# A routed expert layer: w3's product as three products of rounded halves, its rests made on VectorE, and buffers moved to other homes

### Which function is being tuned?

```python
h = einsum('bld,ed->ble', patches, tok_W) + tok_b           # 768 -> 256
q, k, v = h * sign(bv_q), h * sign(bv_k), h * sign(bv_v)    # 16 heads of 16
attn = where(causal, sigmoid(4 * (q @ k.T) * 16 ** -0.5), 0)
h = layernorm(h + attn @ v)
# mixture of experts on h: E = 8, top 2, hidden 352
scores = softmax(h @ gate_w.T); idx = top_k(scores + gate_b, 2); rw = scores at idx
expert(x, w1, b1, w3, b3, w2, b2) = silu((x @ w1 + b1) * (x @ w3 + b3)) @ w2 + b2
y = sum over the 2 chosen of rw * expert_e(h);  z = expert(h, sw1, ..., sb2)   # shared expert
out = layernorm(h + y + z)
```

### Which lines change?

In the 18 steps of one expert w3's product becomes three float32r products as w1's is; the 4 mixed steps keep plain float32 and now load their own expert's w3 from memory as well (mix_w3[0]). ScalarE makes w3_hi in 16 pieces (8 in attention tiles 6 to 13, 8 between the shared expert's units), VectorE makes all 16 pieces of w3_lo: 8 in attention tiles 7 to 14, and 8 between shared gates and routing tables. To find room, the shared result goes into resid (no acc), its first six tiles are stored to memory and brought back after the last mixed step, hsT, the pair tables, x_lo and x_hi have other places, and ScalarE makes the 12 diagonals of routing weights in steps 20 and 21 (before: steps 0 to 3).

```diff
@@ SP
+            for t in range(SF):
+                sp.wait_ge(y_ready, t + 1)
+                sp.dma_start(shared_dram[t * P:(t + 1) * P, :], resid[:, t, :]).then_inc(shared_stored, 16)
...
-                for at, w, x in ((mix_w1[:, 0], w1, own), (mix_w1[:, 1], w1, e), (mix_w3, w3, e)):
+                for at, w, x in ((mix_w1[:, 0], w1, own), (mix_w1[:, 1], w1, e), (mix_w3[0], w3, own), (mix_w3[1], w3, e)):
...
+            sp.wait_ge(mm1_done, MIX_POS[-1] + 1)
+            sp.dma_start(resid[:, 0:SF, :], shared_dram.rearrange("(t p) d -> p t d", p=P)).then_inc(shared_back, 16)
@@ ACT
+            def round_w3(i):
+                act.wait_ge(w3_loaded[i // C], 16)
+                if i >= C * W3_EARLY:
+                    act.wait_ge(zT_ready, NA)
+                at = slice(i * HID, (i + 1) * HID)
+                nc.scalar.activation(w3_hi[:, at], w3s[:, at], ACT.Copy).then_inc(w3_hi_ready, 1)
...
+                if W3_TILE <= t < W3_TILE + C * W3_EARLY:
+                    round_w3(t - W3_TILE)
...
             for i in range(3, UNITS - 1):
+                for j in range(C):
+                    if i - 3 < E - W3_EARLY:
+                        round_w3(C * (W3_EARLY + i - 3) + j)
                 shared_up1(i)
                 shared_silu(i - 1)
...
             silu(0, 0)
-            diagonals(0)
             keep_hidT(0, 0)
             silu(1, 1)
-            diagonals(1)
             for r in range(2, LOOP0):
                 step(r, r % 2)
-                diagonals(r)
-            for j in range(LOOP0, len(SUMMED)):
-                diagonals(j)
...
             for r in range(LOOP1, R):
                 step(r, r % 2)
+                for j in range((r - LOOP1) * 3, (r - LOOP1 + 1) * 3):
+                    diagonals(j)
             keep_hidT(R - 1, (R - 1) % 2)
@@ DVE
+            def rest_of_w3(i):
+                at = slice(i * HID, (i + 1) * HID)
+                dve.wait_ge(w3_hi_ready, i + 1)
+                v.tensor_tensor(w3_lo[:, at], w3s[:, at], w3_hi[:, at], ALU.subtract).then_inc(w3_lo_ready, 1)
...
                 residual(t)
...
+                if W3_TILE < t <= W3_TILE + C * W3_EARLY:
+                    rest_of_w3(t - W3_TILE - 1)
...
             find_slots()
+            rest_of_w3(8)
+            rest_of_w3(9)
             shared_gate(4)
             positions(0)
             positions(1)
+            rest_of_w3(10)
+            rest_of_w3(11)
             shared_gate(5)
+            rest_of_w3(12)
+            rest_of_w3(13)
             weigh()
             keep_shared(0)
             find_tokens()
             shared_gate(6)
             find_experts()
+            rest_of_w3(14)
+            rest_of_w3(15)
             keep_shared(1)
@@ PE, up()
-                for c in range(C):
-                    mm(ps_lo[:, u * 2 + 1, 0:HID], xT[:, u, c * P:(c + 1) * P],
-                       w3s[:, c, bass.ds(e * HID, HID)], start=(c == 0), stop=(c == C - 1))
                 pe.wait_ge(x_hi_ready, r + 1)
+                pairs = ((0, w1_hi, w1_lo), (1, w3_hi, w3_lo))
                 for c in range(C):
-                    mm(ps_lo[:, u * 2, 0:HID], x_hi[:, u, c * P:(c + 1) * P],
-                       w1_lo[:, bass.ds(e * C * HID + c * HID, HID)], start=(c == 0), stop=False)
-                    mm(ps_lo[:, u * 2, 0:HID], x_hi[:, u, c * P:(c + 1) * P],
-                       w1_hi[:, bass.ds(e * C * HID + c * HID, HID)], start=False, stop=False)
+                    for bank, hi, lo in pairs:
+                        at = bass.ds(e * C * HID + c * HID, HID)
+                        mm(ps_lo[:, u * 2 + bank, 0:HID], x_hi[:, u, c * P:(c + 1) * P], lo[:, at],
+                           start=(c == 0), stop=False)
+                        mm(ps_lo[:, u * 2 + bank, 0:HID], x_hi[:, u, c * P:(c + 1) * P], hi[:, at],
+                           start=False, stop=False)
                 pe.wait_ge(x_lo_ready, r + 1)
                 for c in range(C):
-                    last = mm(ps_lo[:, u * 2, 0:HID], x_lo[:, u, c * P:(c + 1) * P],
-                              w1_hi[:, bass.ds(e * C * HID + c * HID, HID)], start=False, stop=(c == C - 1))
+                    for bank, hi, lo in pairs:
+                        last = mm(ps_lo[:, u * 2 + bank, 0:HID], x_lo[:, u, c * P:(c + 1) * P],
+                                  hi[:, bass.ds(e * C * HID + c * HID, HID)], start=False, stop=(c == C - 1))
                 last.then_inc(mm1_done, 1)
...
             pe.wait_ge(w1_lo_ready, C * E)
+            pe.wait_ge(w3_lo_ready, C * E)
```

More of the change, by code:

```diff
@@ L64, in vit_layer @@
     H2 = 2 * HID
+    W3_EARLY = E // 2
+    W3_TILE = 6
     GRP = 3
@@ L74, in vit_layer @@
     h1_dram = nc.dram_tensor("h1_rows", (TOK, D), F32).ap()
+    shared_dram = nc.dram_tensor("shared_rows", (SF * P, D), F32).ap()
     y_dram = nc.dram_tensor("y_rows", (TOP * TOK + R * P, D), F32).ap()
@@ L97, in vit_layer @@
         zT = h1T
+        with ExitStack() as late:
+            x_lo = late.enter_context(nc.sbuf_tensor("x_lo", [P, 2, C * P], F32R))
         lex = sb("lex", [P, NT, E])
@@ L106, in vit_layer @@
         work = sb("work", [P, 6 * HID])
+        POS = 2 * NT * E * E
+        with ExitStack() as early:
+            pos_space = early.enter_context(nc.sbuf_tensor("pos_space", [P, POS], F32))
         hidT = sb("hidT", [P, 2, NHC, P])
         yb = sb("yb", [P, 2, D])
+        with ExitStack() as early:
+            id_space = early.enter_context(nc.sbuf_tensor("id_space", [P, (NT - len(MIXED)) * TOP * P], F32))
         diag = sb("diag", [P, NT - len(MIXED), TOP, P])
@@ L152, in vit_layer @@
         sw13 = sb("sw13", [P, C, H2])
-        w3s = sb("w3s", [P, C, E * HID])
+        with ExitStack() as early:
+            w3s = early.enter_context(nc.sbuf_tensor("w3s", [P, WN], F32))
+        w3_lo = sb("w3_lo", [P, WN], F32R)
         with ExitStack() as early:
@@ L160, in vit_layer @@
         HTN = C * TOK // IMG * PL
[L161 to L168, removed]
         WP = D + TOK
@@ L171, in vit_layer @@
             wp = early.enter_context(nc.sbuf_tensor("wp", [P, KC, WP], F32))
+            hT_all = early.enter_context(nc.sbuf_tensor("hT_all", [P, HTN], F32))
         with ExitStack() as late:
@@ L174, in vit_layer @@
         w1_hi = sb("w1_hi", [P, WN], F32R)
+        w3_hi = sb("w3_hi", [P, WN], F32R)
+        x_hi = sb("x_hi", [P, 2, C * P], F32R)
         xg = sb("xg", [P, 2, D])
-        hsT = sb("hsT", [P, 2, NHC, GT])
+        sb("rest_of_hT", [P, KC * WP + HTN - 2 * WN - 2 * C * P - 2 * D])
         patch = wp[:, :, D:WP]
+        hT = hT_all[:, :].rearrange("p (c t) -> p c t", c=C)
+        hT_images = hT_all[:, :].rearrange("p (c i s) -> p c i s", c=C, s=PL)
         QN = C * HPP * CH
@@ L191, in vit_layer @@
         b13 = scratch[:, 0:E * H2]
+        hsT = scratch[:, E * H2:E * H2 + 2 * NHC * GT].rearrange("p (g j t) -> p g j t", g=2, j=NHC)
         mix_w1 = resid[:, 0:SF, :].rearrange("p t d -> p (t d)")[:, 0:2 * C * HID].rearrange(
             "p (i c n) -> p i c n", i=2, c=C)
-        mix_w3 = h1T[:, 0, 0:C * HID].rearrange("p (c n) -> p c n", c=C)
+        mix_w3 = [id_space[:, 0:C * HID].rearrange("p (c n) -> p c n", c=C),
+                  h1T[:, 0, 0:C * HID].rearrange("p (c n) -> p c n", c=C)]
         mix_w2 = h1T[:, 1, 0:NHC * D].rearrange("p (j d) -> p j d", j=NHC)
@@ L205, in vit_layer @@
         nmr2 = sb("nmr2", [P, NT])
-        route_at = [E * H2]
+        route_at = [0]
         def route_f(n):
             route_at[0] += n
-            return scratch[:, route_at[0] - n:route_at[0]]
+            return id_space[:, route_at[0] - n:route_at[0]]
         lg = sb("lg", [P, NT, E])
@@ L216, in vit_layer @@
         lrec = sb("lrec", [P, NT])
-        pair_a = route_f(NT * E * E).rearrange("p (t e j) -> p t e j", t=NT, e=E)
-        pair_b = route_f(NT * E * E).rearrange("p (t e j) -> p t e j", t=NT, e=E)
+        pair_a = pos_space[:, 0:NT * E * E].rearrange("p (t e j) -> p t e j", t=NT, e=E)
+        pair_b = pos_space[:, NT * E * E:POS].rearrange("p (t e j) -> p t e j", t=NT, e=E)
         sel = sb("sel", [P, NT + 1, E], BF16)
@@ L233, in vit_layer @@
         lo_f = sb("lo_f", [P, TOP * NT])
-        at_pos = scratch[:, E * H2:E * H2 + TOP * NT * P // 2].bitcast(BF16).rearrange("p (i q) -> p i q", q=P)
+        at_pos = pos_space[:, 0:TOP * NT * P // 2].bitcast(BF16).rearrange("p (i q) -> p i q", q=P)
         ids_f = route_f(-(-TOP * NT * 3 * R // 2))
@@ L274, in vit_layer @@
         weights_loaded = sem("weights_loaded")
+        w3_loaded = [sem(f"w3_loaded{e}") for e in range(E)]
+        w3_hi_ready = sem("w3_hi_ready")
+        w3_lo_ready = sem("w3_lo_ready")
+        hid_ones_ready = sem("hid_ones_ready")
+        shared_stored = sem("shared_stored")
+        shared_back = sem("shared_back")
         ones_ready = sem("ones_ready")
@@ L394, in sum_of @@
             if t not in SUMMED:
-                return acc[:, t, :]
+                return resid[:, t, :]
```

(70 more changed lines are left out.)

### Where does the old version spend its time?

The page is one execution under the profiler, slowest core; times in us unless marked ns, Lnnn a source line. Parts: engine busy times, 40 slices in busy tenths (PEclk is TensorE's granted clock), DMA queues, the critical chain, the costliest instruction groups (busy, mean ns, idle before and its releaser), DMA issues.

```text
span 213.3 us, 5421 instructions
## 1 busy us (share of the span) xinstructions
PE 199.1 (93%) x1819; PEld 151.4 (71%) x1819; DVE 124.0 (58%) x369; ACT 102.3 (48%) x229; POOL 86.7 (41%) x126
## 2 busy tenths in 40 slices
PE   7998997998999999899899999999999999999970
PEld 7998965776776556677588687687686687886750
DVE  1899434455445979953746555564574476441672
ACT  5866698775573172223648344443444354322032
POOL 7800099559563000043135453444355442331062
PEclk9999999999999999999999999999999999999997
DMA  6999826454456892011912363363273412011945
GB/s 210 349 369 370 291 68 196 144 151 137 138 151 214 231 354 91 0 52 32 286 54 77 106 222 126 92 236 117 88 258 77 133 56 54 25 51 57 319 165 175
DMA packets 24597, 33.70 MB, mean 158 GB/s; under 512 B 2198, under 2 KB 21243, under 8 KB 24571
## 3 DMA queue, kind: packets, MB, share of 16 engines
q1 hardware_dynamic: 22460, 27.60, 39.8%
q0 software_dynamic: 2112, 5.77, 8.4%
HBM read 26.67 MB, written 5.24 MB: 150 GB/s over the span
## 4 chain that ended last, share of the span: by engine, by line
PE 63%; DVE 12%; issue 10%; POOL 9%; DMA 3%; ACT 1%; SPq 0%; DVEq 0%; POOLq 0%
PE ps_hi L1358 11%; PE ps_lo L1322 11%; PE ps_lo L1309 5%; PE ps_hi L1341 3%; POOL w_lo L561 3%; PE ps_lo L1387 3%; PE ps_lo L1332 3%; PE ps_lo L1328 3%; PE ps_lo L1326 3%; PE ps_hi L1258 3%; PE ps_hi L1406 3%; PE ps_hi L1360 3%; PE ps_lo L1233 3%; PE ps_hi L1296 2%; PE ps_hi L1243 2%
## 5 line engine op out<-in xcount | busy, mean ns | idle before, releaser
L581 POOL DMA_INDIRECT xg<-h_rows,idx x22 | 21.5, 976 | 55.2 <-PE ps_hi L1296 30.6
L994 DVE TENSOR_TENSOR work<-ps_lo,scratch 128x352 f32<-128x352 f32 (+1 forms) x44 | 21.1, 518 | 27.9 <-PE ps_lo L1332 27.3
L589 POOL DMA_INDIRECT y_rows<-yb,dest x22 | 21.7, 986 | 26.9 <-DVE yb L1011 26.9
L1358 PE MATMUL ps_hi<-w2s,hidT 128*128 (+1 forms) x108 | 26.2, 379 | 0.0
L1322 PE MATMUL ps_lo<-w3s,xT 128*128 x72 | 24.8, 467 | 1.0 <-issue 1.0
L1387 PE MATMUL ps_lo<-h1T,sw 128*128 128x384 f32 (+1 forms) x72 | 25.5, 493 | 0.3 <-DVE work L1022 0.3
L642 ACT ACTIVATE scratch<-ps_lo 36x576 f32<-36x576 f32 x32 | 20.6, 644 | 9.8 <-PE ps_lo L1233 9.3
L747 ACT ACTIVATE xT<-ps_hi 128x256 f32<-128x256 f32 x22 | 8.4, 383 | 33.3 <-PE ps_hi L1296 33.3
L1358 PEld LDWEIGHTS ps_hi<-w2s,hidT 128*128 128x128 f32 (+1 forms) x108 | 19.3, 190 | 2.0
L755 ACT ACTIVATE work<-work 128x352 f32<-128x352 f32 x22 | 10.9, 497 | 15.8 <-DVE work L1004 15.8
L1387 PEld LDWEIGHTS ps_lo<-h1T,sw 128*128 128x128 f32 (+1 forms) x72 | 12.4, 181 | 8.4 <-issue 3.0
(11 more groups left out here) (207 smaller groups left out, 450.0 us busy)
## 6 DMA issues: line engine op xcount, KB each, us to landing
w1s<-in_w SPq DMA_DIRECT2D x8, 352.0 KB, 8.3
w3s<-in_w SPq DMA_DIRECT2D x8, 352.0 KB
scratch<-in_b SPq DMA_DIRECT2D x2, 1408.0 KB, 9.2
resid<-in_w SPq DMA_DIRECT2D x8, 352.0 KB, 3.5
yg<-y_rows SPq DMA_DIRECT2D x9, 256.0 KB, 4.7
w2s<-in_w SPq DMA_DIRECT2D x8, 256.0 KB
wp<-in_wp_T SPq DMA_DIRECT2D x4, 432.0 KB, 6.6
wp<-in_wp_T SPq DMA_DIRECT2D x6, 272.0 KB, 4.3
```

The costliest lines, as they stand in the source:

```text
L581: nc.gpsimd.indirect_dma_start(out=xg[:, r % 2, :], out_offset=None, in_=h1_dram, in_offset=bass.IndirectOffsetOnAxis(ap=idx[:, SLOT[r]:SL ...
L589: nc.gpsimd.indirect_dma_start(out=y_dram, out_offset=bass.IndirectOffsetOnAxis(ap=dest[:, SLOT[r]:SLOT[r] + 1], axis=0), in_=yb[:, r % 2, ...
L994: v.tensor_tensor(dst[rows, :], ps_lo[rows, u * 2 + i, 0:HID], b13[rows, bass.ds(e * H2 + i * HID, HID)], ALU.add).then_inc(done, 1)
L1358: last = mm(routed_y_bank(r), hidT[0:m, u, j, :], own, start=start, stop=stop)
```

### How long did it take before?

| quantity | value |
| --- | --- |
| median of 3 runs | 215.62 us (215.26 to 216.21) |
| profiled execution | 215.0 us, span 213.3 us |
| PE busy | 199.1 us (93%) |
| DVE busy | 124.0 us (58%) |
| ACT busy | 102.3 us (48%) |
| POOL busy | 86.7 us (41%) |
| granted TensorE clock, mean | 0.994 |
| chain that ended last | PE 63%, DVE 12%, issue 10%, POOL 9%, DMA 3% |

### What was expected?

The prediction took TensorE, back to back in the routed steps, as the bound. It summed 215.6 - 6.1 + 2.9 + 1.0 + 0.6 = 214.0 us, and said 214.4 us for likelier small stalls, range 211.5 to 217.3.

### Faster or slower?

Slower: a run takes 0.71% more time than it did.

| | before | after |
| --- | --- | --- |
| median of 20 runs | 215.36 us (214.32 to 216.59) | 216.99 us (215.17 to 219.26) |
| ratio of after to before | | 1.0071, 95% interval 1.0051 to 1.009 |
| profiled execution, span | 215.0 us, 213.3 us | 217.88 us, 216.1 us |
| PE busy | 199.1 us | 198.5 us |
| DVE busy | 124.0 us | 132.4 us |

What follows compares the result with a forecast made beforehand.

Steps and rivals of the forecast that it cites:

- gain in the routed steps: 18 routed steps of one expert: three rounded products replace w3's plain one, saving 0.34 us each, 6.1 us in all.
- two larger losses: VectorE's rests before the third shared down product, 2.9 us, and diagonals made in the last two steps, 1.0 us.
- smallest loss: Attention: VectorE's rests of w3 mostly fit its gaps of 0.8 to 1.6 us per tile; 0.6 us allowed.
- whatever a step saves comes through: Routed steps: TensorE runs back to back and other engines finish ahead, so the 6.1 us saving counts in full.
- the way to the other side: Routed steps save only 4.0 us, attention loses 1.9, late ScalarE another 1.0: 218.4 us; chance of slower 0.22.
- six rests on VectorE: Ahead of the third shared down product: rests 8 to 13, about 0.48 us each, add 2.9 us to the chain.
- late diagonals: Last two steps: six diagonals behind step 21's silu end at 191.2 us, delaying first sums and last down product 1.0 us.

### Why was the prediction wrong?

The forecast was 214.4 us, faster than before; the kernel took 216.99. It had a gain in the routed steps and losses in three places, as there are. The two larger losses had nearly the right size; the gain was forecast at twice its size, a fall of the clock was not in the sum, and the smallest loss came from another engine than named.

**The gain was about 3 us, not 6.1: this is the term that was mis-sized, and it alone accounts for the miss.** It was taken as 0.34 us a step: 1.30 us for the plain product of w3, the mean that the chain of waits gives its line, less 0.96 us for three rounded products. The 1.30 came from a share printed as 11%; the chain itself has 10.6%, that is 1.25 us: 1.18 or 1.19 in 12 steps, 1.38 to 1.45 in 6. And the 0.20 us on top does not belong to the product: from the up products of one step to those of the next, where neither is a mixed one nor stands behind one, 3.99 us passed before and 3.78 after, 0.21 us less, which is 1.18 less 0.96 to within 0.01. That makes 3.8 us over 18 steps. The forecast then took it that whatever a step saves comes through, with no new wait. But the step behind each mixed one loses 0.2 us again, between the transposes of the hidden rows and the next up products (1.64 us in place of 1.44), so about 3 are left; why it does is open. With nothing but w3's product put back to one plain product in the changed kernel, the same step took 3.98 us and the routed stretch 2.85 us more (85.44 against 82.59 us); over two traces with the plain product and four with the rounded ones the gain of this stretch is 2.5 to 3.0 us. The forecast had named the first of these dangers as the way to the other side, with 4.0 us in place of 6.1.

**The six rests on VectorE cost 2.6 us, nearly as forecast (2.9).** Six of VectorE's last eight rests of w3 stand ahead of the shared expert's result that TensorE's third down product there waits for, and a pair holds VectorE for 0.87 us. **That TensorE's clock would fall in the gap they make was missed.** TensorE sat idle for 2.74 us, its granted clock fell from 1.00 to 0.50 (2.4 to 1.2 GHz) from 93 us on and was back at 1.00 by 97 us, so that the stretch up to the first routed step took 10.55 us in place of 8.9. This comes in some executions only. In the changed kernel 9 of 18 had a mean clock of 0.983 to 0.987 and a median of 217.51 us, the others 216.25; the profiled execution that shows the fall was of the first kind (0.984). With 40 small products of zeros in the gap the clock stayed at 1.00, the stretch took 8.86 us and the kernel 216.26 us, with no execution of 8 below 0.990. So the fall costs 1.6 to 1.7 us when it comes, and by these figures about 0.7 us of the median, which is near the noise of the medians.

The Trainium skill, "TensorE: Matmul & The Clock Gate", section "What's actually happening", says that the slow clock is the default and activity releases it, and that the hardware's observation runs freely, so that the moment of a change of the clock differs from run to run. The traces fit this: a wait of 2.74 us was followed by the fall in the changed kernel's profiled execution and by none in that of the kernel with w3's product put back (1.00 from 94 to 95 us).

**The late diagonals cost 1.0 us, as forecast.** ScalarE makes the diagonals of routing weights in the last two steps, and TensorE's first sums, which stand ahead of its last down product, wait for them. With the last six made behind the last copy of hidden rows, the kernel took 215.94 us, 1.05 less.

**Attention lost 0.4 us, where 0.6 was allowed, but not by VectorE's rests.** The forecast put this on rests of w3 that do not fit VectorE's gaps. In the traces the 0.4 us stand at one place, where ScalarE makes a piece of w3_hi (0.50 us) ahead of a copy that TensorE waits for: 2.35 us from one tile's statistics to the next in place of 1.95, and 2.34 to 2.36 in four variants of the changed kernel. The rest of the attention stage keeps its length to within 0.02 us. So the size was near by luck; no run moved that piece, and the reading rests on the traces alone. The start of the routing tables also shifts from trace to trace (79.37 to 80.17 us in five traces with the same instructions up to there, 79.69 before the change), by the stage of the patches.

The main cause of the outcome: a gain of only about 3 us was outweighed by where the change put VectorE's late rests, and by the late diagonals. With VectorE's last eight rests moved, unchanged and on the same engine, to places where VectorE has nothing to do, the kernel took 213.35 us, 3.6 us less than with them between gates and tables and 0.7% less than before the change. The gap (2.6 us) and the fall of the clock it brings (0.7 us in the median) make 3.3 of these; the other 0.3 is within what lies between the two sets of runs (the kernel before took 215.11 us beside the one and 215.36 beside the other). Added up from the sizes shown: 215.36 - 3.0 + 0.4 + 2.6 + 0.7 + 1.0 = 217.1 us, against 216.99 measured.

### What carries over to other kernels?

Price a replaced instruction group by the period of the whole step, and where its line shows two lengths take the one without a stall: the difference stayed behind here. Put work that nobody needs soon where its engine is idle, and look for what the next engine waits for: here the same eight operations cost over 3 us or next to nothing by their place in the program. A wait of TensorE as long as the 2.7 us here should be priced with a possible fall of the clock on top, and a kernel whose executions split into two groups by mean granted clock is a sign of it.

### What did the runs show of the hardware that was not expected?

- After an idle time of 2.74 us TensorE's granted clock fell to 0.50 within the stretch from 93 to 97 us in two traces, and was at 1.00 all along after the same 2.74 us in a third, with the same instructions up to there.
- In the step that follows a mixed one (two experts, in halves), 0.2 us are lost around the down products once three rounded products stand for the plain one (129.25 - 127.61 = 1.64 us, against 1.44). The trace names no releaser, and with the plain product the same two steps have equal lengths (3.98 us each); its cause stays open.
- Making 16 more rounded pieces and rests, bringing in 3 MB more (36.72 MB against 33.70 MB) and storing and reloading six shared tiles cost the routed steps nothing that can be seen: 85.44 us in the changed kernel with w3's product put back to the plain one, 85.60 before the change.
